# Attention kernel on eight cores: row maxima of the last six score units taken in four reductions of 512 columns instead of two of 1024

## The chip, the cores and the metric

One Trainium2 chip, all 8 cores. Each core runs the same program on one image of the batch. The metric is the device time in microseconds (us) of the slowest core.

## The reference

Input `x` is (8, 512, 32, 32). Layer 0 is a group norm, a fused projection to queries, keys and values, attention with 8 heads of 64 channels over 1024 positions, an output projection and a residual. Layer 1 works on the 1024 positions as tokens: a linear attention (softmax of the keys over the tokens), then two linear maps, one of them from a 16-entry table, each after a layer norm and each with a residual. The change touches the softmax attention of layer 0:

```python
weight = jnp.einsum('bct,bcs->bts', q * scale, k * scale)
weight = jax.nn.softmax(weight.astype(jnp.float32), axis=1).astype(weight.dtype)
a = jnp.einsum('bts,bcs->bct', weight, v)
```

Note that the softmax runs over `t`, the query positions, so each column `s` (key position) has one maximum and one sum over 1024 queries.

## The kernel before, in words

A core holds one image as 512 channels by 1024 positions. All products are done in three passes of high and low parts, to keep fp32 accuracy. Attention is a loop of 32 units (`UNITS`): 4 pairs of heads by 8 blocks of 128 key positions. Unit `k` computes, for two heads `h`, the scores of 128 keys (partitions) by 1024 queries (free axis), in two halves of 512 queries. Each half has a PSUM tensor of 1024 columns, `s_ps[half]`: 512 columns (one bank) for each head.

The steps of one unit and the engine of each:

- TensorE, `scores(k)` (L489, matmuls L504): 12 matmuls, 6 for a half. Half `half` may overwrite `s_ps[half]` once both exponentials of that half of unit k-1 are done (`exp_done[half]`).
- VectorE, `maximum(k, half)` (L1068): the negated maximum over 512 queries for each head. For units in `HEAD_BY_HEAD` (L97) it is two reductions of 512 columns (L1072), each with its own signal; for all others it is one reduction over both heads, 128x1024 in and 128x2 out (L1075), with one signal.
- ScalarE, `exponentials(k, half, h)` (L906, L912): one exponential of 512 columns for each half and head, with the row sum read out behind it. It waits for the count of `max_ready[half]` that `maxima_until(k, h)` (L100) gives: where the unit is in `HEAD_BY_HEAD`, head 0 waits for the first reduction only.
- VectorE, `joint_maximum(k)` (L1078, L1082), then GpSimd, `shifts(k)` (L1540), then ScalarE, `half_weights(k)` (L915, L918): they bring the two halves to one common maximum.
- GpSimd, `joined_sums(k)` (L1543), VectorE, `reciprocal_sum(k)` (L1084, L1086), GpSimd, `scaled_values(k)` (L1554, L1557 and L1566): the value block, divided by the sums, in `vs`.
- TensorE, `values(k)` (L508, matmuls L517): 8 matmuls of `vs` by the exponentials. It waits for `vs_ready`.

Every engine works through its own list in order. TensorE goes by pairs of units, called duos (L605): `scores(2d)`, filler matmuls, `scores(2d+1)`, `values(2d-1)`, `values(2d)`. The filler of duo 13 (units 26 and 27) is two small products of column means (L468), that of duos 14 and 15 nine matmuls each of the output projection (`EARLY_H`, L69, `projection`, L530). VectorE's list (L1202) for the even unit k of a duo is maximum of both halves, joint maximum, `reciprocal_sum(k-1)`, other work; for the odd unit it is maximum of half 0, `reciprocal_sum(k-1)`, maximum of half 1, joint maximum, other work. The other work in units 26 to 29 is `w_centre` (L1117, L1120; list `W_CENTRE`, L154): two subtractions of 512 columns in each of these units.

Behind unit 31, VectorE waits for all of `vs` and then splits a layer-1 weight in four pieces (L1224) and the last attention output (L1231); the projections of TensorE that end layer 0 wait for that.

`HEAD_BY_HEAD` holds units 10, 12, 18 and 20 before the change. Where `maximum` branches:

```python
if k in HEAD_BY_HEAD:
    for h in range(2):
        nc.vector.tensor_reduce(neg_max[:, k % DEEP, half, h:h + 1], s_ps[half][:, cols(h)], AX_X, ALU.max, negate=True)\
            .then_inc(max_ready[half], 1)
    return
```

Of the kernel before, what the change touches and what calls it, by code (L numbers as in the profile page):

```python
# [33 lines left out]
UNITS = PAIRS * SC  # L34
# [31 lines left out]
ROW_PAIRS = {5: (("Q", 2, 0), ("Q", 2, 1)), 9: (("Q", 3, 0), ("Q", 3, 1))}  # L66
# [27 lines left out]
BANK = dict(BANK_USERS)  # L94


HEAD_BY_HEAD = [2 * duo + 2 * turn for duo in ROW_PAIRS for turn in range(2)]  # L97


def maxima_until(k, h):  # L100

    return k + h + sum(n < k for n in HEAD_BY_HEAD) if k in HEAD_BY_HEAD else k + sum(n < k for n in HEAD_BY_HEAD)

# [73 lines left out]
def program(nc, x, w_qk, w_v, w_proj, b_v0, vectors0, group_mean,  # L177
            w_kv, w_q, w_out, w_ffn, qidx, scales, b_k1, b_v1, vectors1, consts, out):
    with ExitStack() as ctx:
# [847 lines left out]
        def _(dve):  # L1027
# [40 lines left out]
            def maximum(k, half):  # L1068
                dve.wait_ge(scores_ready[half], k + 1)
                if k in HEAD_BY_HEAD:  # L1070
                    for h in range(2):
# [655 lines left out]
```

## Time and profile before

| | |
|---|---|
| median of 3 runs | 357.19 us (357.09 to 357.32) |
| the profiled execution | 357.24 us, span of its slowest core 355.4 us (core 0; the others 354.2 to 354.9) |
| outside the span | 1.84 us |
| busy in the span | TensorE 338.9, VectorE 263.8, ScalarE 176.9, GpSimd 171.2 us |
| granted clock of TensorE | 1.000 on all cores |
| units 26 to 31 on core 0 | first scores at 173.5 us, first matmul that waits for the last attention output at 208.97 us |

Times of rows are microseconds from the start of the span of core 0. A duration in a row reaches to the moment at which the result has landed; two instructions that follow each other on VectorE or ScalarE overlap a little, so the start of the next is earlier than the end of the one before. A row with x2 or x4 is a merged run of equal instructions, its duration from the first start to the last end. What stands in square brackets is the idle time of the engine ahead of the row and what ended it.

### The profile page before, as it was taken

The page shows a single profiled execution, that of the slowest core. Times are in us where ns is not written, and L with a number is a line of the kernel's source. Part 1 is how long each engine was busy: PE and PEld are TensorE (multiplying, and loading weights), DVE is VectorE, ACT ScalarE, POOL GpSimd, SP SyncE. Part 2 cuts the span into 40 slices and gives each one's busy share as a digit, 9 for nine tenths or more (in the row PEclk, how much of TensorE's full clock was granted, in tenths as well). Part 3 has the DMA queues.
Part 4 walks back from the last instruction along what each step waited for, and adds up shares of the span by engine and source line. Part 5 has one row for each costly group of instructions (what it writes and reads, how often), then busy time and mean ns, then how long its engine had stood idle before and what let it go on. Part 6 is the DMA issues. An engine that isn't in the chain of part 4 may idle for free.

```text
span 355.4 us, 5340 instructions; the slowest of 8 cores (354.2 to 355.4 us)
## 1 busy us (share of the span) xinstructions
PE 338.9 (95%) x1820; PEld 231.3 (65%) x1820; DVE 263.8 (74%) x416; ACT 176.9 (50%) x423; POOL 171.2 (48%) x297
## 2 busy tenths in 40 slices
PE   0998999999999999999999999999999999999996
PEld 0875666575465555655344467788888778878775
DVE  2587666767788778678887499869994375489886
ACT  1677555543777668766766935603181332224200
POOL 0234244665677667686444414968650500048450
PEclk9999999999999999999999999999999999999999
DMA  7936000000006000000620023000012000000033
GB/s 188 326 137 240 1 2 0 1 2 0 0 2 238 2 0 3 1 0 2 236 61 1 2 95 143 0 0 2 0 29 91 2 3 0 0 0 2 0 118 120
DMA packets 5786, 18.19 MB, mean 51 GB/s; under 512 B 1024, under 2 KB 1536, under 8 KB 4864
## 3 DMA queue, kind: packets, MB, share of 16 engines
q1 hardware_dynamic: 5760, 17.86, 14.9%
q8 instruction: 15, 0.25, 0.3%
q14 instruction: 11, 0.09, 0.1%
HBM read 15.76 MB, written 2.10 MB: 50 GB/s over the span
## 4 chain that ended last, share of the span: by engine, by line
PE 72%; DVE 9%; POOL 7%; issue 6%; ACT 4%; DMA 2%; SPq 0%; POOLq 0%; DVEq 0%; ACTq 0%
PE fill L430 15%; PE scores L504 12%; PE pv_ps L430 12%; PE scores L430 11%; PE fill L517 8%; PE pv_ps L517 6%; POOL total L1633 5%; DVE neg_max L1075 2%; DMA x_in<-in_x 2%; ACT probs L912 2%; PE fill L484 2%; PE pv_ps L484 2%; DVE centred_t L1256 1%; PE pv_ps L685 1%; DVE scaled L1427 1%
## 5 line engine op out<-in xcount | busy, mean ns | idle before, releaser
L912 ACT ACTIVATE probs<-scores,neg_max 128x512 f32<-128x512 f32 x128 | 86.2, 686 | 53.0 <-DVE neg_max L1075 47.2
L1075 DVE TENSOR_REDUCE neg_max<-scores 128x2 f32<-128x1024 f32 x56 | 67.0, 1216 | 22.1 <-PE scores L504 22.0
L504 PE MATMUL scores<-qq,kk 64*128 64x512 f32 x384 | 53.7, 407 | 1.6 <-ACT probs L912 1.1
L504 PEld LDWEIGHTS scores<-qq,kk 64*128 64x128 f32 x384 | 33.8, 184 | 26.1 <-issue 13.4
L517 PE MATMUL pv_ps<-probs,vs 128*64 128x512 f32 x128 | 30.1, 601 | 0.8 <-POOL vs L1566 0.7
L1540 POOL TENSOR_TENSOR max_shift<-joint_max,neg_max 128x4 f32<-128x4 f32 x32 | 11.6, 361 | 38.1 <-DVE joint_max L1082 38.0
L517 PE MATMUL fill<-probs,vs 128*64 128x512 f32 x128 | 29.8, 600 | 0.1
L1633 POOL TENSOR_TENSOR total<-tok 128x512 f32<-128x512 f32 x4 | 6.9, 1715 | 41.4 <-DVE tok L1432 28.7
L430 PE MATMUL pv_ps<-xn,wqk 128*128 128x512 f32 x96 | 26.1, 397 | 0.5 <-ACT xn L876 0.5
L912 ACT ACTIVATION_READ_ACCUMULATOR probs<-scores,neg_max 128x1 f32 x128 | 25.9, 203 | 0.0
L1566 POOL TENSOR_TENSOR vs<-v_sb,factor 128x128 f32<-128x128 f32 x64 | 24.3, 400 | 2.5
L430 PE MATMUL pv_ps<-wv,xn 128*128 128x512 f32 x96 | 24.2, 401 | 0.5 <-DVE kk L1048 0.5
L430 PE MATMUL fill<-wkv,t_split 128*128 128x512 f32 x96 | 23.7, 395 | 0.0
L430 PE MATMUL scores<-wkv,t_split 128*128 128x512 f32 x96 | 23.0, 392 | 0.0
L430 PEld LDWEIGHTS pv_ps<-wv,xn 128*128 128x128 f32 x96 | 17.4, 188 | 6.9 <-issue 2.5
L430 PEld LDWEIGHTS pv_ps<-xn,wqk 128*128 128x128 f32 x96 | 17.7, 188 | 5.9 <-issue 2.6
L430 PEld LDWEIGHTS fill<-wkv,t_split 128*128 128x128 f32 x96 | 17.9, 188 | 4.0 <-issue 0.5
L430 PEld LDWEIGHTS scores<-wkv,t_split 128*128 128x128 f32 x96 | 17.9, 188 | 3.8
L517 PEld LDWEIGHTS pv_ps<-probs,vs 128*64 128x64 f32 x128 | 8.2, 136 | 18.3 <-issue 11.9
L517 PEld LDWEIGHTS fill<-probs,vs 128*64 128x64 f32 x128 | 8.4, 136 | 16.7 <-issue 11.8
L1535 POOL TENSOR_SCALAR nf_line<-nf_q 128x512 f32<-128x512 int32 x26 | 17.2, 662 | 3.8 <-DVE nf_early L1114 2.2
L1557 POOL TENSOR_TENSOR factor<-half_weight,inv_sum 128x4 f32<-128x4 f32 x32 | 7.3, 228 | 18.7 <-DVE inv_sum L1086 18.7
(200 smaller groups left out, 672.7 us busy)
## 6 DMA issues: line engine op xcount, KB each, us to landing
x_in<-in_x SPq DMA_DIRECT2D x4, 512.0 KB, 7.2
raw_qk<-in_w_qk SPq DMA_DIRECT2D x8, 256.0 KB, 11.3
wkv_raw<-in_w_kv SPq DMA_DIRECT2D x1, 2048.0 KB, 9.2
x_res<-in_x SPq DMA_DIRECT2D x4, 512.0 KB, 6.8
out<-tok SPq DMA_DIRECT2D x7, 256.0 KB, 2.3
raw_v<-in_w_v SPq DMA_DIRECT2D x1, 1024.0 KB, 12.2
raw_p<-in_w_proj SPq DMA_DIRECT2D x1, 1024.0 KB, 8.2
nf_q<-in_qidx SPq DMA_DIRECT2D x1, 1024.0 KB, 10.1
```

Source lines behind the costliest of these rows:

```text
L430: mm = pe.matmul(out_ps, stationary(a, c), moving(m, c), start=(k == 0), stop=(k == len(all_steps) - 1))
L484: mm = pe.matmul(tile_ps[BANK[t]], wqk[pair][rows, a, c, 0:P], xn[rows, m, c, cols(t[2])], start=(turn == 0 and at == 0), stop=(turn == 1 ...
L504: mm = pe.matmul(s_ps[half][:, cols(h)], kk[rows, pair % 2, a, s * P:(s + 1) * P], qq[rows, pair % 2, m, cols(half)], start=(n == 0), stop ...
L517: mm = pe.matmul(tile_ps[bank][64 * h:64 * h + 64, :], vs[:, k % 2, half, h * HD:(h + 1) * HD], probs[k % DEEP][:, h, cols(half)], start=( ...
L685: mm = pe.matmul(ctx_ps[64 * h:64 * h + 64, p, :], ke[:, n, d:d + HD], v1[:, n % 4, 2 * p + h, :], start=(n == 0 and p == 0), stop=(n == S ...
L912: nc.scalar.activation(probs[at][:, h, cols(half)], s_ps[half][:, cols(h)], ACT.Exp, bias=neg_max[:, at, half, h:h + 1], accum_out=row_sum ...
L1075: nc.vector.tensor_reduce(neg_max[:, k % DEEP, half, :], s_ps[half][:, :].rearrange("p (h n) -> p h n", h=2), AX_X, ALU.max, negate=True). ...
L1535: nc.gpsimd.tensor_scalar(dst, nf4_q[:, c, :], -float(first), slope, ALU.add, ALU.mult).then_inc(nf4_lined, 1)
L1540: nc.gpsimd.tensor_tensor(max_shift[:, at, :, :], joint_max[:, at, :].unsqueeze(1).to_broadcast([P, 2, 2]), neg_max[:, at, :, :], ALU.subt ...
L1557: nc.gpsimd.tensor_tensor(factor[:, at, :, :], half_weight[:, at, :, :], inv_sum[:, at, :].unsqueeze(1).to_broadcast([P, 2, 2]), ALU.mult) ...
L1566: nc.gpsimd.tensor_tensor(vs[:, k % 2, half, :].rearrange("p (h d) -> p h d", h=2), v_sb[:, s, pair * P:(pair + 1) * P].rearrange("p (h d) ...
L1633: nc.gpsimd.tensor_tensor(buffer[:, :], part[0] if c == 1 else buffer[:, :], part[1], ALU.add).then_inc(done, 1)
```

## The change

Units 26 to 31 are added to `HEAD_BY_HEAD`. In each of them the two reductions of 1024 columns become four of 512 columns, and the exponentials of head 0 wait for the first reduction of their half only. Nothing else is changed: TensorE, ScalarE and GpSimd have the same lists, and VectorE has 12 reductions more.

```diff
-HEAD_BY_HEAD = [2 * duo + 2 * turn for duo in ROW_PAIRS for turn in range(2)]
+HEAD_BY_HEAD = [2 * duo + 2 * turn for duo in ROW_PAIRS for turn in range(2)] + list(range(UNITS - 6, UNITS))
```

## Rows read from the trace of the kernel before

**Rows 1.** The page, busy time by engine, share and instructions.

```profile
PE 338.9 (95%) x1820; PEld 231.3 (65%) x1820; DVE 263.8 (74%) x416; ACT 176.9 (50%) x423; POOL 171.2 (48%) x297
```

**Rows 2.** Chain that ended last, 173 to 211 us: start, us, what.

```profile
197.55 1.24 DVE neg_max L1075
...
203.68 0.04 DVE wkv L1224
```

**Rows 3.** Timeline of TensorE, duos 13 and 14: start, us, instructions.

```profile
177.25 0.96 PE L504 MATMUL scores<-qq,kk 64*128 64x512 f32 x6 [0.18 <-ACT probs L912]
178.59 0.96 PE L504 MATMUL scores<-qq,kk 64*128 64x512 f32 x6 [0.38 <-ACT probs L912]
179.48 3.65 PE L517 MATMUL pv_ps<-probs,vs 128*64 128x512 f32 x16
183.07 1.67 PE L504 MATMUL scores<-qq,kk 64*128 64x512 f32 x12
184.67 2.35 PE L430 MATMUL fill<-a_sb,wp 128*128 128x512 f32 x9
186.94 0.97 PE L504 MATMUL scores<-qq,kk 64*128 64x512 f32 x6
188.18 0.96 PE L504 MATMUL scores<-qq,kk 64*128 64x512 f32 x6 [0.27 <-ACT probs L912]
189.08 3.65 PE L517 MATMUL pv_ps<-probs,vs 128*64 128x512 f32 x16
...
208.97 1.65 PE L430 MATMUL fill<-a_sb,wp 128*128 128x512 f32 x6 [0.21 <-DVE a_sb L1231]
```

**Rows 4.** Reductions by line: durations in ns, minimum, median, maximum.

```profile
L1072 DVE TENSOR_REDUCE neg_max<-scores x16: 679/681/693, 98.0 to 147.3; 128x1 f32<-128x512 f32 x16
L1075 DVE TENSOR_REDUCE neg_max<-scores x56: 1200/1216/1225, 30.0 to 198.8; 128x2 f32<-128x1024 f32 x56
```

**Rows 5.** Timeline of VectorE: maxima of units 10, 26 and 28.

```profile
98.03 2.48 DVE L1072 TENSOR_REDUCE neg_max<-scores 128x1 f32<-128x512 f32 x4 [0.63 <-PE scores L504]
...
174.50 2.36 DVE L1075 TENSOR_REDUCE neg_max<-scores 128x2 f32<-128x1024 f32 x2 [0.69 <-PE scores L504]
...
184.09 2.36 DVE L1075 TENSOR_REDUCE neg_max<-scores 128x2 f32<-128x1024 f32 x2 [1.32 <-PE scores L504]
```

**Rows 6.** Timeline of ScalarE: exponentials of units 10 and 26.

```profile
98.76 0.69 ACT L912 ACTIVATE probs<-scores,neg_max 128x512 f32<-128x512 f32 x1 [1.19 <-DVE neg_max L1072]
...
99.44 0.69 ACT L912 ACTIVATE probs<-scores,neg_max 128x512 f32<-128x512 f32 x1
...
175.75 0.69 ACT L912 ACTIVATE probs<-scores,neg_max 128x512 f32<-128x512 f32 x1 [1.57 <-DVE neg_max L1075]
```

**Rows 7.** Timeline of VectorE, what stands around the odd units 27 and 29.

```profile
177.70 1.28 DVE L1120 TENSOR_TENSOR wkv_raw<-wkv_raw,fill 128x512 f32<-128x512 f32 x2
178.89 1.22 DVE L1075 TENSOR_REDUCE neg_max<-scores 128x2 f32<-128x1024 f32 x1
180.03 0.16 DVE L1086 RECIPROCAL inv_sum<-sum_both 128x2 f32<-128x2 f32 x1
...
186.70 1.27 DVE L1120 TENSOR_TENSOR wkv_raw<-wkv_raw,fill 128x512 f32<-128x512 f32 x2
187.95 1.22 DVE L1075 TENSOR_REDUCE neg_max<-scores 128x2 f32<-128x1024 f32 x1
189.09 0.15 DVE L1086 RECIPROCAL inv_sum<-sum_both 128x2 f32<-128x2 f32 x1
```

**Rows 8.** Timeline of GpSimd: scaled values of units 8, 26 and 28.

```profile
94.26 0.76 POOL L1566 TENSOR_TENSOR vs<-v_sb,factor 128x128 f32<-128x128 f32 x2
...
180.54 0.76 POOL L1566 TENSOR_TENSOR vs<-v_sb,factor 128x128 f32<-128x128 f32 x2
...
189.61 0.76 POOL L1566 TENSOR_TENSOR vs<-v_sb,factor 128x128 f32<-128x128 f32 x2
```

**Rows 9.** Timeline of TensorE, 94.9 to 95.5 us: a product that waited for `vs`.

```profile
94.81 1.08 PE L517 MATMUL pv_ps<-probs,vs 128*64 128x512 f32 x4 [0.65 <-POOL vs L1566]
```

## The prediction, made before the changed kernel was run

> **What bounds the kernel now.** I read the page first: TensorE is busy in 95% of the span, VectorE in 74%, ScalarE in 50%, GpSimd in 48% [rows 1]. A change that adds VectorE work can then only pay where TensorE stands still for VectorE or for what follows it, so the next view was the chain of waits in the stretch of the changed units, 173 to 211 us. There the chain leaves TensorE: it runs from the scores of the even unit over a reduction to the exponentials [rows 2] and back to the scores of the odd unit. At its end it runs over the exponentials of unit 31 and the scaled values to VectorE, which starts its last work at 203.68 [rows 2], and from there to the matmul at 208.97 [rows 3].
>
> The timeline of TensorE gives the size. Twelve score matmuls that wait for nothing take 184.67 - 183.07 = 1.60 us [rows 3]. Those of unit 29 take 189.08 - 186.94 = 2.14, a stall of 0.54, because half 1 waits for the exponentials of unit 28 [rows 3]. Those of unit 27 take 179.48 - 177.25 = 2.23, and 0.18 of idle time stands ahead of them: 0.81 together [rows 3]. Duo 15 repeats duo 14 about 9.6 us later: the reduction of unit 31 starts at 197.55 [rows 2], that of unit 29 at 187.95 [rows 7]. So there are 1.89 us of stalls in three duos, and behind them 0.21 us in which TensorE waits for VectorE at 208.97 [rows 3].
>
> **What the change gives: a shorter way to the first exponential.** With one reduction of 1024 columns, which takes 1216 ns against 681 for 512 [rows 4], the first exponential of unit 26 starts 175.75 - 174.50 = 1.25 us after the reduction [rows 5, 6]. In unit 10, which already has the short form, it is 98.76 - 98.03 = 0.73 us [rows 5, 6]. The gain is 0.52 us. ScalarE keeps it: it was idle for 1.57 us before the first exponential of unit 26, and its exponentials follow each other every 99.44 - 98.76 = 0.68 us [rows 6], slower than the 0.60 us at which short reductions arrive (worked out next). The second reduction is thus always in time.
>
> **What it costs: VectorE's list gets longer.** Four short reductions take 2.48 us, two long ones 2.36 [rows 5]. That is 0.12 us a unit, 0.06 a half. In steps: a long one starts 2.36 - 1.22 = 1.14 after the one before, a short one (2.48 - 0.68) / 3 = 0.60. Twelve more instructions are 6 x 0.12 = 0.72 us of VectorE time, and it matters only what stands behind them in the same list: `reciprocal_sum` of the even unit, which releases GpSimd's `vs` and so `values` of that unit on TensorE. From the trace, a matmul that really waits for `vs` starts 94.81 - 94.26 = 0.55 us after GpSimd began it [rows 8, 9]. `values` of two units take 183.07 - 179.48 = 3.59, the second starting half-way [rows 3].
>
> Duo 13. The scores of 27 would end 0.52 earlier, at 178.96. But VectorE has no gap between its maxima of unit 26 and those of 27: the subtractions at 177.70 last until 178.98, and the next reduction starts at 178.89 [rows 7]. So the maximum of 27 starts 0.12 later, and the reciprocal, behind two short reductions, 0.18 later. `vs` of 26 moves from 180.54 [rows 8] to 180.72 and its matmul can start at 181.27. That is when it starts already: 179.48 + 1.79 = 181.27 [rows 3]. The cover was 181.27 - 181.09 = 0.18 us and the lengthened list uses all of it. Duo 13 gives nothing: the stall for exponentials becomes a stall for `vs`.
>
> Duo 14. VectorE was idle for 1.32 us ahead of unit 28 [rows 5], so nothing is carried over from unit 27. The exponentials of 28 come 0.52 earlier, which lets half 1 of the scores of 29 start at 188.18 - 0.52 = 187.66, before TensorE is there (186.94 + 0.80 = 187.74) [rows 3]. The stall goes: 0.54. The reduction of 29 follows the two subtractions at once (186.70 + 1.27 = 187.97 [rows 7]), so again the reciprocal is 0.18 late, `vs` starts at 189.61 + 0.18 = 189.79 [rows 8] and its matmul may start at 190.34. TensorE arrives at 189.08 - 0.54 + 1.79 = 190.33. Just enough; I take 0.54, with the next wait due at once.
>
> Duo 15. There are no subtractions in units 30 and 31, so the reduction of 31 starts with its scores, and the reciprocal of 30 is only 0.06 late. In duo 14 `vs` was ready 189.08 + 1.79 - 189.61 - 0.55 = 0.71 ahead of TensorE [rows 3, 8]; with the same spacing in duo 15, 0.71 - 0.54 - 0.06 = 0.11 is left. The stall of 0.54 goes. What follows hangs on the exponentials of 31: they start 0.52 earlier against their scores, and so do the reciprocal, `vs`, VectorE's last work and the matmul at 208.97. TensorE's own 0.54 doesn't count there, since it already waited 0.21 for VectorE [rows 3].
>
> Sum: 0 (duo 13) + 0.54 (duo 14) + 0.52 (duo 15, by VectorE's end) = 1.06 us. Everything behind 208.97 follows from that matmul or from the weight split at 203.68; the loads there are issued behind the split too, so the rest moves as a whole. The profiled execution goes from 357.24 to 356.18, and the median of 357.19, which it lies 0.05 above, to 356.1.
>
> **The uncertain price, from both sides.** With e for the extra VectorE time of a half, duo 13 changes by 3e - 0.18. At e = 0 that is a gain of 0.18 more, 1.24 in all: 355.9. At the other end a short reduction could hold VectorE for its full 0.68 us [rows 4], e = (1.36 - 1.14) = 0.22: duo 13 loses 0.48, duo 14 gets back 0.05 (its `vs` binds: 3 x 0.22 - 0.71 = -0.05), duo 15 another 0.49: 357.1. I take 0.06, because all 16 short reductions lie between 679 and 693 ns [rows 4] and four in a row were measured [rows 5].
>
> The page Perfetto Trace Analysis of the Trainium skill (Optimizing Scalar/DVE Operations) puts VectorE's cost for each instruction that reads PSUM at about 125 ns and advises grouping where the engine is saturated. An e of 0.125 as an estimate from it would give 356.5; the measured 0.06 decides against that size. The same section says that breaking instructions up can help where an engine is not saturated but causes bubbles on others; by it duo 13, where VectorE is full, would gain nothing and duo 15 would gain, which is what the rows say too.
>
> **Rivals.**
> 1. Duo 13 pays as well. If `vs` of 26 is not what TensorE meets next, because a matmul that finds `vs` ready late starts sooner than 0.55 after it (the 0.55 rests on one case [rows 8, 9]), the 0.52 of unit 27 is added: 1.58 in all, 355.6. Against it: VectorE's list there has no gap [rows 7].
> 2. The lengthened list costs more than 0.06 a half in units 26 to 29, e between 0.1 and 0.22, and the gain shrinks to something between 0.8 and 0.1: 356.4 to 357.1. Against it: rows 5.
> 3. Slower. The same list, beyond the point at which `vs` of 26 and of 28 cost more than the two stalls give: e over 0.24, a short reduction every 0.69 us. The place is VectorE between 174.50 and 190. At 0.80 us each (e = 0.46) duo 13 loses 1.20 and duo 14 0.67, duo 15 gives 0.25 back: 358.8. It would need reductions slowed by what ScalarE or GpSimd do beside them; the 16 of the trace show a spread of 14 ns only [rows 4].
> 4. The gain is there at 208.97 and is lost behind it, where another engine sets the pace from something that did not move: 356.8 to 357.2. I find no wait there that doesn't start from a step that moves.
>
> **How the numbers follow.** Forecast 356.1: 0.60. Rival 1 (355.6): 0.12. Rival 2: 0.14. Rival 4: 0.09. Rival 3: 0.05. A measurement of this kernel can tell about 0.2%, 0.71 us, from no change; faster by more than that means under 356.48. That holds for the forecast, rival 1 and somewhat less than half of rival 2: 0.78. No difference: 0.17. Slower: 0.05. The range from 355.5 to 356.8 takes in the forecast, rival 1, e = 0 and most of rival 2, some 0.82.
>
> **What the profile after would show.** 40 short reductions and 44 long ones. The first exponential 0.73 us after the first reduction in units 26 to 31. The scores of units 29 and 31 in one run of 12 matmuls, those of 27 nearly so, and then `values` of 26 held up by `vs`. The matmul of 208.97 at about 207.9. It would be wrong if the first exponential did not come 0.5 us earlier, if TensorE waited for `vs` in duo 14 or 15 for more than 0.1 us, or if short reductions took over 0.7 us.

## The result, and the profile after

The changed kernel takes 356.25 us in the median, the kernel before 357.35 in the same sessions. Two of the changed kernel's eight runs fell in a slow state of the chip (402 us); that median counts them, without them it is 356.08, and the ratios here and below leave such runs out. The ratio is 0.997 with a 95% interval of 0.9959 to 0.998, a gain of 1.07 us (0.7 to 1.5). Forecast were 1.06 us and a time of 356.1. The profiled execution took 356.09 us, its span is 354.2 (core 3, the slowest there), against 357.24 and 355.4 before.

The page of the kernel after, busy time by engine and the two groups of reductions:

```profile
PE 338.8 (96%) x1820; PEld 231.1 (65%) x1820; DVE 264.4 (75%) x428; ACT 177.1 (50%) x423; POOL 171.0 (48%) x297
...
L1075 DVE TENSOR_REDUCE neg_max<-scores 128x2 f32<-128x1024 f32 x44 | 52.6, 1216 | 17.1 <-PE scores L504 17.0
...
L1072 DVE TENSOR_REDUCE neg_max<-scores 128x1 f32<-128x512 f32 x40 | 25.0, 682 | 8.2 <-PE scores L504 8.2
```

VectorE has 12 instructions more and is busy 0.6 us longer than in [rows 1]; the kernel is shorter all the same. What was gained is waiting, and the timeline of TensorE after (core 3) shows where:

```profile
173.41 1.67 PE L504 MATMUL scores<-qq,kk 64*128 64x512 f32 x12
...
176.92 2.03 PE L504 MATMUL scores<-qq,kk 64*128 64x512 f32 x12
178.88 1.94 PE L517 MATMUL pv_ps<-probs,vs 128*64 128x512 f32 x8
181.12 1.94 PE L517 MATMUL pv_ps<-probs,vs 128*64 128x512 f32 x8 [0.30 <-POOL vs L1566]
182.99 1.65 PE L504 MATMUL scores<-qq,kk 64*128 64x512 f32 x12
...
186.85 1.68 PE L504 MATMUL scores<-qq,kk 64*128 64x512 f32 x12
188.46 3.65 PE L517 MATMUL pv_ps<-probs,vs 128*64 128x512 f32 x16
192.04 1.66 PE L504 MATMUL scores<-qq,kk 64*128 64x512 f32 x12
...
201.10 2.36 PE L430 MATMUL scores<-a_sb,wp 128*128 128x512 f32 x9
...
207.80 1.67 PE L430 MATMUL fill<-a_sb,wp 128*128 128x512 f32 x6 [0.20 <-DVE a_sb L1231]
```

The same view of the kernel before, the rows at the borders of the duos that [rows 3] does not hold:

```profile
173.49 1.67 PE L504 MATMUL scores<-qq,kk 64*128 64x512 f32 x12
...
192.66 1.67 PE L504 MATMUL scores<-qq,kk 64*128 64x512 f32 x12
...
202.26 2.34 PE L430 MATMUL scores<-a_sb,wp 128*128 128x512 f32 x9
```

The scores of units 29 and 31 are now one run of 12 matmuls each, where before the second half waited for exponentials [rows 3]. In duo 13 the wait for exponentials ahead of the scores of 27 is gone too, but a new one stands at 181.12: TensorE waits 0.30 us for the scaled values of GpSimd. Inside the scores of 27 some waiting is left: they take 178.88 - 176.92 = 1.96 us, where twelve such matmuls that wait for nothing take 1.60 [rows 3]. From border to border, in us:

| stretch | before | after | difference |
|---|---|---|---|
| duo 13, scores of 26 to scores of 28 | 183.07 - 173.49 = 9.58 | 182.99 - 173.41 = 9.58 | 0.00 |
| duo 14, to the scores of 30 | 192.66 - 183.07 = 9.59 | 192.04 - 182.99 = 9.05 | -0.54 |
| duo 15, to the projection behind it | 202.26 - 192.66 = 9.60 | 201.10 - 192.04 = 9.06 | -0.54 |
| to the matmul that needs the last attention output | 208.97 - 202.26 = 6.71 | 207.80 - 201.10 = 6.70 | -0.01 |
| from there to the end of the span | 355.4 - 208.97 = 146.4 | 354.2 - 207.80 = 146.4 | 0.0 |

The sum is 35.48 to 34.39, 1.09 us less. The rest of the difference between the two profiled executions lies ahead of unit 26 (0.08) and outside the spans.

That the exponentials come earlier is seen on ScalarE (kernel after, timeline, units 26 and 28), and why duo 13 gives nothing on VectorE and GpSimd (same kernel, the stretch of units 26 and 27, then the reciprocal and the scaled values of unit 28):

```profile
175.16 0.69 ACT L912 ACTIVATE probs<-scores,neg_max 128x512 f32<-128x512 f32 x1 [1.04 <-DVE neg_max L1072]
...
184.72 0.69 ACT L912 ACTIVATE probs<-scores,neg_max 128x512 f32<-128x512 f32 x1 [2.16 <-DVE neg_max L1072]
```

```profile
174.43 2.48 DVE L1072 TENSOR_REDUCE neg_max<-scores 128x1 f32<-128x512 f32 x4 [0.68 <-PE scores L504]
...
177.76 1.28 DVE L1120 TENSOR_TENSOR wkv_raw<-wkv_raw,fill 128x512 f32<-128x512 f32 x2
178.96 1.28 DVE L1072 TENSOR_REDUCE neg_max<-scores 128x1 f32<-128x512 f32 x2
180.16 0.15 DVE L1086 RECIPROCAL inv_sum<-sum_both 128x2 f32<-128x2 f32 x1
...
183.99 2.48 DVE L1072 TENSOR_REDUCE neg_max<-scores 128x1 f32<-128x512 f32 x4 [1.04 <-PE scores L504]
...
186.73 1.26 DVE L1120 TENSOR_TENSOR wkv_raw<-wkv_raw,fill 128x512 f32<-128x512 f32 x2
187.91 1.28 DVE L1072 TENSOR_REDUCE neg_max<-scores 128x1 f32<-128x512 f32 x2
189.11 0.15 DVE L1086 RECIPROCAL inv_sum<-sum_both 128x2 f32<-128x2 f32 x1
```

```profile
180.67 0.76 POOL L1566 TENSOR_TENSOR vs<-v_sb,factor 128x128 f32<-128x128 f32 x2
...
189.63 0.76 POOL L1566 TENSOR_TENSOR vs<-v_sb,factor 128x128 f32<-128x128 f32 x2
```

The first exponential starts 175.16 - 174.43 = 0.73 us after its reduction (1.25 before [rows 5, 6]), and again 184.72 - 183.99 = 0.73. The reciprocal of unit 26 stands 180.16 - 174.43 = 5.73 behind the first reduction of its unit, before 180.03 - 174.50 = 5.53 [rows 5, 7]: 0.20 later.

### The profile page after: what moved, and what is told of

Same layout as the page of the kernel before. It is cut to its first block, busy times and chain, and to the rows that moved or that the text cites. A ratio compares the mean times of both kernels' runs of the same rounds, so it can differ in the third digit from the quotient of the medians.

```text
span 354.2 us, 5352 instructions; the slowest of 8 cores (353.2 to 354.2 us)
## 1 busy us (share of the span) xinstructions
PE 338.8 (96%) x1820; PEld 231.1 (65%) x1820; DVE 264.4 (75%) x428; ACT 177.1 (50%) x423; POOL 171.0 (48%) x297
## 2 busy tenths in 40 slices
DMA packets 5786, 18.19 MB, mean 51 GB/s; under 512 B 1024, under 2 KB 1536, under 8 KB 4864
## 4 chain that ended last, share of the span: by engine, by line
PE 72%; DVE 9%; POOL 7%; issue 6%; ACT 3%; DMA 2%; SPq 0%; POOLq 0%; DVEq 0%; ACTq 0%
PE fill L430 16%; PE scores L504 12%; PE pv_ps L430 12%; PE scores L430 11%; PE fill L517 8%; PE pv_ps L517 6%; POOL total L1633 5%; DMA x_in<-in_x 2%; PE fill L484 2%; PE pv_ps L484 2%; DVE centred_t L1256 1%; PE pv_ps L685 1%; DVE neg_max L1075 1%; DVE scaled L1427 1%; DVE neg_max L1072 1%
## 5 line engine op out<-in xcount | busy, mean ns | idle before, releaser
L1075 DVE TENSOR_REDUCE neg_max<-scores 128x2 f32<-128x1024 f32 x44 | 52.6, 1216 | 17.1 <-PE scores L504 17.0
L1072 DVE TENSOR_REDUCE neg_max<-scores 128x1 f32<-128x512 f32 x40 | 25.0, 682 | 8.2 <-PE scores L504 8.2
```

Source lines behind the costliest of these rows:

```text
L1075: nc.vector.tensor_reduce(neg_max[:, k % DEEP, half, :], s_ps[half][:, :].rearrange("p (h n) -> p h n", h=2), AX_X, ALU.max, negate=True). ...
```

## The experiments

Theory: the gain of 0.52 us in the start of the exponentials pays where TensorE or the end of the loop waits for just these, and it is lost where VectorE's longer list delays the reciprocal that TensorE meets next. Main rival: each unit that is changed pays its share. All ratios are against the kernel before in the same session, with 95% intervals; differences in us are those ratios times 357.4. Beside them stands the stretch from the first score matmul of unit 26 to the matmul that needs the last attention output, on the slowest core of the profiled execution. It tells more than the times: over the eight cores of one execution it spreads by at most 0.06 us, in each of the kernels of the table.

| run | short in units | ratio (interval) | us | stretch |
|---|---|---|---|---|
| before | - | 1 | 0 | 208.97 - 173.49 = 35.48 |
| the change | 26 to 31 | 0.997 (0.9959 to 0.998) | -1.07 | 207.80 - 173.41 = 34.39 |
| e1 | 26, 27 | 1.0001 (0.9992 to 1.001) | 0.0 | 208.98 - 173.51 = 35.47 |
| e2 | 28 to 31 | 0.9969 (0.9957 to 0.9981) | -1.1 | 208.16 - 173.76 = 34.40 |
| e3 | 28, 30, 31 | 0.9968 (0.9957 to 0.9979) | -1.1 | 208.47 - 174.07 = 34.40 |
| e4 | 28, 30 | 0.9983 (0.9974 to 0.9993) | -0.6 | 208.45 - 173.51 = 34.94 |
| e5 | 26 to 31, a subtraction moved | 0.995 (0.9936 to 0.9964) | -1.8 | 207.36 - 173.48 = 33.88 |
| e6 | none, a subtraction moved | 0.9998 (0.9988 to 1.0007) | -0.1 | 209.07 - 173.65 = 35.42 |
| e7 | 26, 28, 30, 31, a subtraction moved | 0.9952 (0.9939 to 0.9965) | -1.7 | 207.65 - 173.79 = 33.86 |
| e8 | 26 to 31, a reduction added | 0.9991 (0.9982 to 1.0001) | -0.3 | 208.86 - 173.90 = 34.96 |

**e1, duo 13 alone.**

```diff
-HEAD_BY_HEAD = [2 * duo + 2 * turn for duo in ROW_PAIRS for turn in range(2)]
+HEAD_BY_HEAD = [2 * duo + 2 * turn for duo in ROW_PAIRS for turn in range(2)] + [26, 27]
```

> Short reductions in units 26 and 27 only (duo 13), long ones in 28 to 31. Theory, VectorE's list: the exponentials of 26 come 0.52 us earlier and the scores of 27 with them, but the scaled values of 26 come 0.18 us later because VectorE has no gap there, and values of 26 starts when it started before. Time as before, within 0.1 us; from the first score matmul of unit 26 to that of unit 28 9.58 us as before. Rival, every duo pays alike: a third of the 1.07 us, 0.36 us faster than before.

The time is that of before, and the interval leaves out the 0.36 us of the rival. TensorE of e1 (timeline, core 6) shows the exchange of one wait for another:

```profile
173.51 1.67 PE L504 MATMUL scores<-qq,kk 64*128 64x512 f32 x12
...
177.03 2.04 PE L504 MATMUL scores<-qq,kk 64*128 64x512 f32 x12
179.00 1.94 PE L517 MATMUL pv_ps<-probs,vs 128*64 128x512 f32 x8
181.22 1.94 PE L517 MATMUL pv_ps<-probs,vs 128*64 128x512 f32 x8 [0.29 <-POOL vs L1566]
183.09 1.65 PE L504 MATMUL scores<-qq,kk 64*128 64x512 f32 x12
```

Duo 13 takes 183.09 - 173.51 = 9.58, as before. The values of 25 start earlier, those of 26 about when they did.

**e2, duos 14 and 15 alone.** The list that is added is `[28, 29, 30, 31]`.

> Short reductions in units 28 to 31 only (duos 14 and 15), long ones in 26 and 27. Theory, VectorE's list: all of the gain is here, 1.06 us faster than before, the same time as the change as given. Rival, every duo pays alike: two thirds, 0.71 us faster than before.

All of the gain is here: 34.40 against 34.39 in the stretch. The interval of the times alone would just admit the rival's 0.71.

**e3, without unit 29.** The list that is added is `[28, 30, 31]`.

> Short reductions in units 28, 30 and 31 only. Theory: the exponentials of an odd unit that TensorE's next scores don't wait for are worth nothing, so leaving unit 29 out costs nothing: 1.06 us faster than before, with VectorE 0.06 us earlier at the reciprocal of unit 28. Rival, every unit that is changed pays alike (1.07 us over six units, 0.18 each): 0.54 us faster than before.

The same again, 34.40, and the rival's 0.54 lies outside the interval. The reciprocal of unit 28 stands 5.05 us behind the first reduction of its unit, 5.13 in e2 (189.72 - 184.67 and 189.49 - 184.36, timelines of VectorE): 0.08 earlier, and the stretch shows nothing of it. Half of the change's twelve extra reductions, those of 26, 27 and 29, bring nothing in this kernel.

**e4, without unit 31.** The list that is added is `[28, 30]`.

> Short reductions in units 28 and 30 only. Theory: both stalls of TensorE in the scores of 29 and 31 go (0.54 us each), but the end of the loop hangs on the exponentials of unit 31, which come only 0.54 us earlier (by duo 14) and no more. So 0.54 us faster than before, and TensorE's wait for VectorE at the last attention output grows from 0.21 to about 0.75 us. Rival, the two stalls of TensorE are the whole gain: 1.06 us faster than before, with the wait at the last attention output unchanged.

The rival falls. Both stalls in the scores are gone, as the theory had it, and half of the gain is lost behind them. TensorE of e4 (timeline, core 2):

```profile
186.96 1.67 PE L504 MATMUL scores<-qq,kk 64*128 64x512 f32 x12
...
196.02 1.67 PE L504 MATMUL scores<-qq,kk 64*128 64x512 f32 x12
...
201.21 2.36 PE L430 MATMUL scores<-a_sb,wp 128*128 128x512 f32 x9
...
208.45 1.66 PE L430 MATMUL fill<-a_sb,wp 128*128 128x512 f32 x6 [0.75 <-DVE a_sb L1231]
```

The projection starts at 201.21, 27.70 us after the scores of unit 26 at 173.51 (28.77 before, 27.69 with the change); then TensorE waits 0.75 us for VectorE instead of 0.21. At the end of the loop it is the exponentials of unit 31 that count.

**e5, the cover restored.** One subtraction of unit 26 is done in unit 27, behind the reciprocal that TensorE waits for; all six units are short.

```diff
-W_CENTRE = {26: [(0, 0), (0, 1)], 27: [(0, 2), (0, 3)], 28: [(1, 0), (1, 1)], 29: [(1, 2), (1, 3)]}
+W_CENTRE = {26: [(0, 0)], 27: [(0, 1), (0, 2), (0, 3)], 28: [(1, 0), (1, 1)], 29: [(1, 2), (1, 3)]}
```

> The change as given, and one of the two subtractions of unit 26 on VectorE is done in unit 27 instead (one and three instead of two and two). Theory, VectorE's list: the reduction of unit 27 starts 0.5 us or so earlier, the scaled values of 26 with it, and values of 26 no longer waits; duo 13 then gives its 0.45 us (from 9.58 to 9.13 us), and the time is 1.5 us under that of before, 0.45 under the change as given. Rival, the stretch is bound by something else (the exponentials of 26 and 27, or the work on VectorE as a sum, which is the same): the same time as the change as given, 1.06 us under before.

VectorE of e5 (timeline, core 1), then TensorE:

```profile
177.82 0.68 DVE L1120 TENSOR_TENSOR wkv_raw<-wkv_raw,fill 128x512 f32<-128x512 f32 x1
178.42 1.28 DVE L1072 TENSOR_REDUCE neg_max<-scores 128x1 f32<-128x512 f32 x2
179.62 0.15 DVE L1086 RECIPROCAL inv_sum<-sum_both 128x2 f32<-128x2 f32 x1
```

```profile
173.48 1.65 PE L504 MATMUL scores<-qq,kk 64*128 64x512 f32 x12
...
178.95 3.65 PE L517 MATMUL pv_ps<-probs,vs 128*64 128x512 f32 x16
182.53 1.67 PE L504 MATMUL scores<-qq,kk 64*128 64x512 f32 x12
```

The reciprocal comes 179.62 - 173.48 = 6.14 after the scores of 26 began, 0.61 earlier than in the change (180.16 - 173.41 = 6.75). The two products of 25 and 26 are one run of 16 matmuls with no wait, and duo 13 takes 182.53 - 173.48 = 9.05: the third 0.53 us (0.45 was expected). The rival's 1.06 is outside the interval. By the times this version is 1.8 us (1.3 to 2.3) under the kernel before in that session. Its interval overlaps that of the change (0.7 to 1.5); the stretch, 33.88 against 34.39, tells the two apart.

**e6, the move without short reductions.** The same edit of `W_CENTRE` on the kernel before.

> The kernel before with only that subtraction moved from unit 26 to 27, all reductions of units 26 to 31 long. Theory: duo 13 is then still held by the exponentials of 26 (the stall in the scores of 27) and nothing is gained: the time of before within 0.1 us. Rival, VectorE's list alone held duo 13: 0.4 us faster than before.

Nothing: 35.42 against 35.48. The interval (0.25 us slower to 0.43 faster) would not quite exclude the rival, the stretch does. Two waits end close to each other in duo 13, and taking away either alone shows nothing in the time.

**e7, only the units that count.** The list that is added is `[26, 28, 30, 31]`, with the move of e5.

> Short reductions in units 26, 28, 30 and 31 only, long ones in 27 and 29, and the subtraction moved from unit 26 to 27. Theory: the odd units 27 and 29 need no short reductions, so this has all that pays: 1.5 us under before, the same as the one with all six units and the move, within 0.1 us. Rival, every changed unit pays: 0.36 us slower than the one with all six and the move.

33.86 against 33.88 of e5, with four extra reductions fewer. The rival's 0.36 us is not in the stretch.

**e8, the suspected cost made larger.** All six units are short, and VectorE has one reduction more ahead of the reciprocal of unit 26; its result, in a column `scrap` made for it, is not used.

```diff
                 maximum(k, 0)
+                if k == 27:
+                    dve.wait_ge(evacuated["V"], SC)
+                    nc.vector.tensor_reduce(scrap[:, :], v_sb[:, 0, :], AX_X, ALU.max)
                 if place == 1:
                     reciprocal_sum(k - 1)
```

> The change as given with one more reduction of 512 columns on VectorE in unit 27, of a block that lies ready, into a place that nobody reads, between the maxima of its half 0 and the reciprocal of unit 26. It adds work that the result doesn't need. Theory: duo 13 waits for the scaled values of 26, which wait for that reciprocal, so all of the added 0.60 us is seen: 0.46 us faster than before instead of 1.06. Rival, the wait has cover, or the reciprocal isn't what binds: the time of the change as given.

VectorE of e8 (timeline, core 2; lines are shifted by the edit), then TensorE:

```profile
179.43 1.28 DVE L1073 TENSOR_REDUCE neg_max<-scores 128x1 f32<-128x512 f32 x2
180.63 0.68 DVE L1208 TENSOR_REDUCE scrap<-v_sb 128x1 f32<-128x512 f32 x1
181.22 0.16 DVE L1087 RECIPROCAL inv_sum<-sum_both 128x2 f32<-128x2 f32 x1
```

```profile
182.19 1.94 PE L518 MATMUL pv_ps<-probs,vs 128*64 128x512 f32 x8 [0.90 <-POOL vs L1570]
184.06 1.66 PE L505 MATMUL scores<-qq,kk 64*128 64x512 f32 x12
```

The wait for `vs` grows from 0.30 to 0.90, and duo 13 from 9.58 to 184.06 - 173.90 = 10.16: 0.58 of the 0.60 us comes through. The measured time (0.3 us faster than before, 0.6 faster to no difference) fits the expected 0.46 and not the rival's 1.06.

## Why the prediction was right

**The gain of a short reduction.** 0.52 us was forecast from unit 10 and unit 26; the profile after has 0.73 us from the reduction to the exponential, as forecast.

**Duo 13 gives nothing.** Right, and e1 shows it alone, e8 that the reciprocal of unit 26 is the reason, e5 that the gain is there once the list is shorter ahead of it. Two terms inside this step were off and cancelled. The matmul that waits for `vs` starts 181.12 - 180.67 = 0.45 us after GpSimd began, as in e1 and e8, not 0.55 as the one case in [rows 8, 9] had it, so it started 0.07 earlier than I had it (against the scores of 26). But the eight matmuls behind the wait take 182.99 - 181.12 = 1.87 us instead of half of 3.59, 0.08 more. The cover was thus some 0.28 us; the longer list used 0.20 of it, and the rest went because the eight no longer stand in one run with the eight ahead of them. That duo 13 came out at 0.00 us is in part luck.

**Duo 14, 0.54.** Right to 0.01. The reciprocal of unit 28 was 0.12 us late (189.11 - 183.99 = 5.12 against 189.09 - 184.09 = 5.00 [rows 5, 7]), not 0.18. The prediction read the reduction of 29 as following the subtractions at once. Before the change it started 187.95 - 186.70 = 1.25 us after their start [rows 7], after it 187.91 - 186.73 = 1.18, as in duo 13 (178.89 - 177.70 = 1.19 [rows 7]): some 0.06 us was a wait for its scores, which took up part of the longer list. So the next wait was not as close as forecast, also for the 0.45 of duo 13 in place of 0.55, and TensorE shows none.

**Duo 15 and the end, 0.52.** Right: -0.54 in the duo and -0.01 behind it. The steps are in the timelines of TensorE, ScalarE and VectorE, scores and exponentials of unit 31 before, then the same and VectorE's last work after:

```profile
196.54 0.97 PE L504 MATMUL scores<-qq,kk 64*128 64x512 f32 x6
...
198.81 0.69 ACT L912 ACTIVATE probs<-scores,neg_max 128x512 f32<-128x512 f32 x1
```

```profile
195.90 1.68 PE L504 MATMUL scores<-qq,kk 64*128 64x512 f32 x12
...
197.64 0.69 ACT L912 ACTIVATE probs<-scores,neg_max 128x512 f32<-128x512 f32 x1
...
202.51 4.63 DVE L1224 TENSOR_TENSOR wkv<-wkv_raw,wkv 128x1024 fp32r<-128x1024 f32 x4 [1.15 <-POOL vs L1566]
```

The exponentials start 198.81 - 196.54 = 2.27 us after the scores began, with the change 197.64 - 195.90 = 1.74: 0.53 earlier. From the start of VectorE's last work to the matmul it is 207.80 - 202.51 = 5.29, as before (208.97 - 203.68 [rows 2, 3]). That the end of the loop goes by the exponentials of 31 and VectorE, not by TensorE's stall, is what e4 separates: with both stalls gone but unit 31 long, the gain is 0.54.

**What is behind.** The 146.4 us behind the loop are the same to 0.1, so rival 4 (lost later) is out. Rival 3 (slower) needed a short reduction every 0.69 us; four in a row still take 2.48. Rival 2 is out by the same row. Rival 1 (duo 13 pays as well) is out for the change as given; e5 shows the edit that makes its 355.6 nearly true.

The section Optimizing Scalar/DVE Operations of the page Perfetto Trace Analysis of the Trainium skill says that breaking instructions up may help where an engine causes bubbles and is not saturated, and grouping where it is. The runs agree in part. In duo 13 VectorE has no gap between the maxima of 26 and those of 27, and e1 gains nothing there. But in e5 it has none either, with the same work in sum, and the same split pays 0.53 us after a move of one 0.6 us instruction: what decides here is which instructions stand ahead of the one that is waited for, not how full the engine is.

## What to carry to other kernels

Splitting an instruction pays the difference in the moment at which its first part is ready, but only where somebody waits for that part; ask this for each place (here three of six units, 28, 30 and 31) and follow the wait to the end of the stage, not to the first engine that stops idling (e4). Then read what stands behind the split instruction in its own engine's list: its longer time is paid by whoever waits for that. Where two waits end within a few tenths of each other, each fix alone shows nothing (e1, e6) and both together pay (e5: 0.53 us), so a null result of one edit doesn't prove it worthless.

## What I had not expected of the hardware

A run of matmuls that is broken in two costs a little more, also where it is not a wait that breaks it. The eight matmuls of one `values` take 1.87 us behind a wait for `vs` (183.09 - 181.22 in e1, 184.06 - 182.19 in e8, 182.99 - 181.12 in the change), half of a run of 16 takes 1.79. But those of unit 31, which stand alone and show no wait, take 206.39 - 204.53 = 1.86 as well (kernel before, timeline of TensorE):

```profile
204.53 1.94 PE L517 MATMUL pv_ps<-probs,vs 128*64 128x512 f32 x8
206.39 2.37 PE L430 MATMUL scores<-a_sb,wp 128*128 128x512 f32 x9
```

The delay from the start of GpSimd's scaling to the matmul that waits for it was 0.45 us in the change, e1 and e8 but 0.55 in unit 8 of the kernel before, from which the prediction took it. Unit 8 is not like unit 26: as the first of its pair of heads it waits also for its PSUM bank (kernel.py, L514; the bank had been free since 83.3 us). The trace of the kernel before has there, from 94.70 us, a separate semaphore instruction of 0.05 us (L515) ahead of the load of the weights at 94.78; in the change the load at 181.12 waits for `vs` itself. That this makes the 0.1 us is read from the trace; no run tests it.
